# Reciprocal square roots in nine steps for eleven, and a shorter key scale, in an eight-core layer kernel

**Profiler page.** The page is one execution under the profiler, slowest core; times in us unless marked ns, Lnnn a source line. Parts: engine busy times, 40 slices in busy tenths (PEclk is TensorE's granted clock), DMA queues, the critical chain, the costliest instruction groups (busy, mean ns, idle before and its releaser), DMA issues. The chain is left out here.

```text
span 384.2 us, 7052 instructions; the slowest of 8 cores (374.8 to 384.2 us)
## 1 busy us (share of the span) xinstructions
PE 329.8 (86%) x2670; PEld 279.3 (73%) x2670; DVE 275.3 (72%) x693; ACT 205.3 (53%) x533; POOL 167.8 (44%) x216
## 2 busy tenths in 40 slices
PE   5988875858679889999899988889999879499996
PEld 5766764634578559878788966669889778379996
DVE  1366778899986898588787799785792946925913
ACT  0471576639547643168783986651035769324524
POOL 3002085773688881192211688952000044503914
PEclk9899998899969995599999999995567999879999
DMA  7901031003321220004004011125000197000000
GB/s 133 333 23 56 3 109 55 0 1 109 126 95 49 84 90 2 4 0 165 0 1 165 1 57 55 56 76 202 2 2 1 54 342 302 2 0 3 0 3 27
DMA packets 8242, 26.78 MB, mean 70 GB/s; under 512 B 1680, under 2 KB 2320, under 8 KB 7696
## 3 DMA queue, kind: packets, MB, share of 16 engines
q1 hardware_dynamic: 8064, 26.06, 19.5%
q10 hardware_dynamic: 144, 0.26, 0.8%
HBM read 26.06 MB, written 0.26 MB: 69 GB/s over the span
## 5 line engine op out<-in xcount | busy, mean ns | idle before, releaser
L1276 DVE SCALAR_TENSOR_TENSOR cbuf<-bank,taps,cbuf 128x254 f32<-128x254 f32 (+2 forms) x192 | 75.9, 474 | 14.7 <-ACT cbuf L943 14.6
L570 PE MATMUL bank<-xT,wraw 128*128 128x256 f32 x192 | 46.0, 386 | 6.9 <-DVE cbuf L1276 6.8
L570 PEld LDWEIGHTS bank<-xT,wraw 128*128 128x128 f32 x192 | 35.0, 190 | 15.8 <-DVE cbuf L1276 7.5
L549 POOL TENSOR_TENSOR lane_T<-lane_T,lane_p 128x31 f32<-128x31 f32 (+15 forms) x62 | 36.5, 588 | 4.9
L546 POOL TENSOR_TENSOR lane_p<-diag_u,lane_T 128x31 f32<-128x31 f32 (+15 forms) x62 | 31.3, 505 | 10.8 <-DVE diag_u L1338 6.1
L943 ACT ACTIVATE cbuf<-bank,taps 128x256 f32<-128x256 f32 x64 | 26.0, 479 | 14.6 <-PE bank L570 14.6
L570 PE MATMUL bank<-goT,wo 128*128 128x256 f32 x128 | 30.8, 396 | 1.5 <-ACT goT L943 1.5
L570 PEld LDWEIGHTS bank<-goT,wo 128*128 128x128 f32 x128 | 24.9, 198 | 6.2 <-issue 2.7
L405 POOL TENSOR_TENSOR wg_l<-wg_s,wg_h 128x2048 fp32r<-128x2048 f32 x1 | 4.5, 4532 | 50.8 <-ACT wg_h L943 50.8
L505 POOL TENSOR_TENSOR V<-upto_t,g_hi 128x512 fp32r<-128x512 f32 x16 | 16.6, 1040 | 16.6 <-PE bank L570 16.6
L570 PE MATMUL bank<-kq 128*128 128x256 f32 x64 | 20.0, 454 | 4.1 <-DVE Bm L1304 4.1
(11 more groups left out here) (247 smaller groups left out, 915.8 us busy)
## 6 DMA issues: line engine op xcount, KB each, us to landing
wraw<-in_pieces SPq DMA_DIRECT2D x24, 512.0 KB, 3.5
wo<-in_wo SPq DMA_DIRECT2D x8, 512.0 KB, 4.6
wg_s<-in_wg SPq DMA_DIRECT2D x1, 1024.0 KB, 6.8
wu_s<-in_wu SPq DMA_DIRECT2D x1, 1024.0 KB, 10.9
bgu_s<-in_bgu SPq DMA_DIRECT2D x1, 1024.0 KB, 8.4
wd_s<-in_wd SPq DMA_DIRECT2D x1, 1024.0 KB, 11.1
qg_s<-in_qg SPq DMA_DIRECT2D x1, 768.0 KB, 5.8
qu_s<-in_qu SPq DMA_DIRECT2D x1, 768.0 KB, 8.4
```

Source lines behind the costliest of these rows:

```text
L549: pool.tensor_tensor(rows, rows, prod, ALU.add).then_inc(d_solve.sem, 1)
L570: return pe.matmul(out_, lhsT, rhs, start=start, stop=stop)
L1276: i = dve.scalar_tensor_tensor(out=whole[:, h].rearrange("p (b t) -> p b t", b=NB)[:, :, back:S], in0=before[:, h].rearrange("p (b t) -> p ...
```

**Starting point.**

- time, median of 3: 383.07 us
- profiled execution, its own time: 386.0 us
- its span on the slowest core (core 6): 384.2 us
- spans of the other cores: 374.8 to 381.4 us
- mean granted TensorE clock, by core: 0.902 to 0.914
- TensorE matmul, busy: 329.8 us (86%)
- VectorE, busy: 275.3 us (72%) in 693 operations
- ScalarE, busy: 205.3 us (53%)
- GpSimd, busy: 167.8 us (44%)
- granted clock, 257 to 295 us: 0.60
- granted clock, 343 to 384 us: 1.00

**Reference program.**

```python
def _l2norm(x, eps=1e-06):
    return x * jax.lax.rsqrt(jnp.sum(x * x, axis=-1, keepdims=True) + eps)
...
q, k = _l2norm(q), _l2norm(k)
k_beta = k * beta[..., None]
A = jnp.tril(-(k_beta @ jnp.swapaxes(k, -1, -2)) * decay, -1)
T = jax.scipy.linalg.solve_triangular(eye - A, jnp.broadcast_to(eye, A.shape), lower=True)
...
```

**Change tried.**

`rsqrt` had a seed by the integer trick (two operations) and three Newton steps of three operations. It now has the seed, one third-order step of four operations that leaves the result without its factor 0.375, and one Newton step of three that takes the factor in. The callers' constants carry the factor. The masks add eps as the diagonal is read, and one operation writes both signs of the key scale, from a `beta` that is stored with both signs.

```diff
+CUBIC = 0.375
-        FAC = 4
+        FAC = 2
-        NEWT = 11
+        NEWT = 9
...
-                dve.tensor_scalar(beta[:], for_heads[0], 0.5, 0.5, ALU.mult, ALU.add).then_inc(gates, 1)
+                dve.tensor_scalar(beta[:, 0], for_heads[0], 0.5, 0.5, ALU.mult, ALU.add).then_inc(gates, 1)
+                dve.tensor_scalar(beta[:, 1], for_heads[0], -0.5, -0.5, ALU.mult, ALU.add)
...
             def rsqrt(y, v, t, steps, first):
...
-                for k in range(3):
-                    steps.wait(dve, n)
-                    dve.tensor_tensor(t, y, y, ALU.mult).then_inc(steps.sem, 1)
-                    steps.wait(dve, n + 1)
-                    dve.scalar_tensor_tensor(out=t, in0=t, scalar=-0.5, in1=v, op0=ALU.mult, op1=ALU.mult).then_inc(steps.sem, 1)
-                    steps.wait(dve, n + 2)
-                    dve.scalar_tensor_tensor(out=y, in0=t, scalar=1.5, in1=y, op0=ALU.add, op1=ALU.mult).then_inc(steps.sem, 1)
-                    n += 3
+                dve.tensor_tensor(t, y, y, ALU.mult).then_inc(steps.sem, 1)
+                steps.wait(dve, n + 2)
+                dve.tensor_tensor(t, t, v, ALU.mult).then_inc(steps.sem, 1)
+                steps.wait(dve, n + 3)
+                dve.scalar_tensor_tensor(out=t, in0=t, scalar=-10.0 / 3.0, in1=t, op0=ALU.add, op1=ALU.mult).then_inc(steps.sem, 1)
+                steps.wait(dve, n + 4)
+                dve.scalar_tensor_tensor(out=y, in0=t, scalar=5.0, in1=y, op0=ALU.add, op1=ALU.mult).then_inc(steps.sem, 1)
+                steps.wait(dve, n + 5)
+                dve.tensor_tensor(t, y, y, ALU.mult).then_inc(steps.sem, 1)
+                steps.wait(dve, n + 6)
+                dve.scalar_tensor_tensor(out=t, in0=t, scalar=-0.5 * CUBIC * CUBIC, in1=v, op0=ALU.mult, op1=ALU.mult).then_inc(steps.sem, 1)
+                steps.wait(dve, n + 7)
+                dve.scalar_tensor_tensor(out=y, in0=t, scalar=1.5, in1=y, op0=ALU.add, op1=ALU.mult).then_inc(steps.sem, 1)
...
             def masks(m):
...
-                                             op0=ALU.mult, op1=ALU.mult, accum_out=ksum[:, G * m + n:G * m + n + 1]).then_inc(d_kd.sem, 1)
+                                             op0=ALU.add, op1=ALU.mult, accum_out=ksum[:, G * m + n:G * m + n + 1]).then_inc(d_kd.sem, 1)
                 d_kd.wait(dve, G * m + G)
-                dve.tensor_scalar(ksum[:, pairs], ksum[:, pairs], EPS, None, ALU.add).then_inc(d_fac.sem, 1)
-                d_fac.wait(dve, FAC * m + 1)
                 dve.reciprocal(krec[:, pairs], ksum[:, pairs]).then_inc(d_fac.sem, 1)
                 seen(m, 0)
-                d_fac.wait(dve, FAC * m + 2)
-                dve.tensor_tensor(cpos[:, pairs], beta[:, KG * m:KG * m + KG].rearrange("p k b h -> p (k b) h"),
-                                  krec[:, pairs].rearrange("p (b h) -> p b h", h=1).broadcast_to([P, G, HH]), ALU.mult).then_inc(d_fac.sem, 1)
-                d_fac.wait(dve, FAC * m + 3)
-                dve.tensor_scalar(cneg[:, pairs], cpos[:, pairs], -1.0, None, ALU.mult).then_inc(d_fac.sem, 1)
-                d_fac.wait(dve, FAC * m + 4)
+                d_fac.wait(dve, FAC * m + 1)
+                dve.tensor_tensor(csign[:, :, pairs], beta[:, :, KG * m:KG * m + KG].rearrange("p a k b h -> p a (k b) h"),
+                                  krec[:, pairs].rearrange("p (a b h) -> p a b h", a=1, h=1).broadcast_to([P, 2, G, HH]), ALU.mult).then_inc(d_fac.sem, 1)
+                d_fac.wait(dve, FAC * m + 2)
                 inverted(m, 0)
```

More of the change, by code:

```diff
@@ L161, in build @@
         own = tile(top, "own", [P, 1])
-        beta = tile(top, "beta", [P, NK, NB, HH])
+        beta = tile(top, "beta", [P, 2, NK, NB, HH])
         gdec = tile(top, "gdec", [P, NK, NB, HH])
@@ L174, in build @@
         knorm = tile(top, "knorm", [P, GROUPS * G])
-        cpos = tile(top, "cpos", [P, GROUPS * G, HH])
-        cneg = tile(top, "cneg", [P, GROUPS * G, HH])
+        csign = tile(top, "csign", [P, 2, GROUPS * G, HH])
+        cpos, cneg = csign[:, 0], csign[:, 1]
         so = tile(top, "so", [P, GROUPS * UG])
@@ L1253, in rsqrt @@
                 dve.tensor_scalar(y.bitcast(I32), t.bitcast(I32), -1.0, RSQRT_SEED, ALU.mult, ALU.add).then_inc(steps.sem, 1)
-                n += 2
-                for k in range(3):
-                    steps.wait(dve, n)
-                    dve.tensor_tensor(t, y, y, ALU.mult).then_inc(steps.sem, 1)
-                    steps.wait(dve, n + 1)
-                    dve.scalar_tensor_tensor(out=t, in0=t, scalar=-0.5, in1=v, op0=ALU.mult, op1=ALU.mult).then_inc(steps.sem, 1)
-                    steps.wait(dve, n + 2)
-                    dve.scalar_tensor_tensor(out=y, in0=t, scalar=1.5, in1=y, op0=ALU.add, op1=ALU.mult).then_inc(steps.sem, 1)
-                    n += 3
+                n += 1
+                steps.wait(dve, n + 1)
+                dve.tensor_tensor(t, y, y, ALU.mult).then_inc(steps.sem, 1)
[11 more added lines that the diff above has]
+                dve.scalar_tensor_tensor(out=y, in0=t, scalar=1.5, in1=y, op0=ALU.add, op1=ALU.mult).then_inc(steps.sem, 1)
             def convolve(kind, n):
@@ L1286, in factors @@
                 d_ss.wait(dve, m + 1)
-                dve.tensor_scalar(qeps[:, G * m:G * m + G], small[:, G * m:G * m + G], EPS * DK, EPS * EPS * DK, ALU.mult, ALU.add).then_inc(d_ss_read.sem, 1)
+                dve.tensor_scalar(qeps[:, G * m:G * m + G], small[:, G * m:G * m + G], EPS * DK / (CUBIC * CUBIC), EPS * EPS * DK / (CUBIC * CUBIC), ALU.mult, ALU.add).then_inc(d_ss_read.sem, 1)
             def key_products(m):
@@ L1314, in masks @@
                     d_gk.wait(dve, 2 * m + n // 2 + 1)
-                    dve.scalar_tensor_tensor(out=att[:, m % ATT_SLOTS, UG - G + n, :], in0=key_products(m)[n // 2][:, n % 2, 0, :], scalar=1.0, in1=ident[:],
-                                             op0=ALU.mult, op1=ALU.mult, accum_out=ksum[:, G * m + n:G * m + n + 1]).then_inc(d_kd.sem, 1)
+                    dve.scalar_tensor_tensor(out=att[:, m % ATT_SLOTS, UG - G + n, :], in0=key_products(m)[n // 2][:, n % 2, 0, :], scalar=EPS, in1=ident[:],
+                                             op0=ALU.add, op1=ALU.mult, accum_out=ksum[:, G * m + n:G * m + n + 1]).then_inc(d_kd.sem, 1)
                 d_kd.wait(dve, G * m + G)
-                dve.tensor_scalar(ksum[:, pairs], ksum[:, pairs], EPS, None, ALU.add).then_inc(d_fac.sem, 1)
-                d_fac.wait(dve, FAC * m + 1)
                 dve.reciprocal(krec[:, pairs], ksum[:, pairs]).then_inc(d_fac.sem, 1)
                 seen(m, 0)
+                d_fac.wait(dve, FAC * m + 1)
+                dve.tensor_tensor(csign[:, :, pairs], beta[:, :, KG * m:KG * m + KG].rearrange("p a k b h -> p a (k b) h"),
+                                  krec[:, pairs].rearrange("p (a b h) -> p a b h", a=1, h=1).broadcast_to([P, 2, G, HH]), ALU.mult).then_inc(d_fac.sem, 1)
                 d_fac.wait(dve, FAC * m + 2)
-                dve.tensor_tensor(cpos[:, pairs], beta[:, KG * m:KG * m + KG].rearrange("p k b h -> p (k b) h"),
-                                  krec[:, pairs].rearrange("p (b h) -> p b h", h=1).broadcast_to([P, G, HH]), ALU.mult).then_inc(d_fac.sem, 1)
-                d_fac.wait(dve, FAC * m + 3)
-                dve.tensor_scalar(cneg[:, pairs], cpos[:, pairs], -1.0, None, ALU.mult).then_inc(d_fac.sem, 1)
-                d_fac.wait(dve, FAC * m + 4)
                 inverted(m, 0)
@@ L1349, in key_norms @@
                 d_knewt.wait(dve, NEWT * (step + 1))
-                dve.tensor_tensor(knorm[:, pairs], nt[:, 0, :], ksum[:, pairs], ALU.mult).then_inc(d_knorm.sem, 1)
+                dve.scalar_tensor_tensor(out=knorm[:, pairs], in0=nt[:, 0, :], scalar=CUBIC, in1=ksum[:, pairs], op0=ALU.mult, op1=ALU.mult).then_inc(d_knorm.sem, 1)
             def spread(step):
@@ L1376, in out_norms @@
                 dve.scalar_tensor_tensor(out=v.rearrange("p (b h) -> p b h", h=HH),
-                                         in0=so[:, units].rearrange("p (b h) -> p b h", h=HH), scalar=1.0 / DV,
+                                         in0=so[:, units].rearrange("p (b h) -> p b h", h=HH), scalar=1.0 / (CUBIC * CUBIC * DV),
                                          in1=qeps[:, G * m:G * m + G].rearrange("p (b h) -> p b h", h=1).broadcast_to([P, G, HH]),
```

**Outcome.** Run time went down by 3.1%.

The kernel after took 371.7 us (median of four runs, 369.9 to 377.46), the kernel before beside it 382.69 us; by the ratio of the comparable runs, 0.9694 (95% interval 0.9641 to 0.9748), that is 11.7 us less (9.6 to 13.7). One of the four runs, the 377.46, had a lower granted clock on one half of the chip and is not in the ratio. Forecast were 6.3 us less, 376.8 us, in a range from 372.0 to 381.0.

The account below looks back on a forecast made before the run. The prediction took VectorE's short chains to be held by GpSimd's operations, with TensorE waiting for the last gate. Savings of 4.4 + 0.4 + 1.5 = 6.3 us took 383.1 to 376.8 us, range 372.0 to 381.0.

Parts of the forecast that it names:

- Nine steps end just ahead of the wd split: Last gate: nine root steps from 327.87 end near 329.7, before GpSimd's split at 329.75; all cores expected to escape.
- TensorE's 4.4 us wait goes: Last gate: TensorE's longest wait there disappears, saving 4.4 us and no more, since work is still queued ahead.
- Masks 6 and 7, two gates and the second key norm give 1.5 us: Ahead of GpSimd's second lane solve: about 2 us of steps removed, 1.5 us counted because waits absorb part.
- Gate 4 gives 0.4 us: Gate 4, also in the chain of waits: its root loses two steps, saving 0.4 us.
- The danger that a fuller TensorE is granted less clock: Split still catches root; less idle TensorE gets 0.60 clock some 8 us more: about 386 us; slower by over 1%: 0.05.

**Why the prediction came out too small.**

The main cause of the measured 11.7 us (ratio 0.9694, 0.9641 to 0.9748) is that in the last output gate the reciprocal root now ends before GpSimd begins the low part of its split of the wd weights, one operation of 4.5 us. In the kernel before an operation of that root stood for 4.4 to 4.5 us on each of the eight cores until the split had ended, TensorE waited for it, and then worked at a lower clock. The stretch from the gate to the next residual sum took 16.35 us and takes 9.58 us, 6.8 us less. With the split alone moved behind the root, and no VectorE operation removed, the same stretch fell by 6.3 us and the whole kernel from 384.45 to 379.69 us (ratio 0.9876, 0.983 to 0.9922).

- *Nine steps end just ahead of the wd split, on all cores, because the gate before is shorter too.* Right. The split begins 2.30 to 2.33 us after the root's first operand is ready, on every core (before: 1.49 to 2.03), and the last of nine steps starts at 1.65. At the 1.49 to 1.56 us that four cores had before, nine steps would have been late, so the earlier end of GpSimd's operation ahead of it, the split of the bgu weights, was needed there; that part is read from the traces and was not run by itself. With five operations of no use, 1.0 us, put ahead of the new root, six cores were caught again and lost 5.8 to 7.4 us.
- *TensorE's 4.4 us wait goes, and no more than that, because its queued work comes first.* This step failed: the term of 4.4 us measured 6.8 us. The wait went, and the work behind it became shorter as well, which the term left out. In standing idle for 4.4 us TensorE's granted clock fell from 1.00 to 0.50, 1.2 GHz, and eight transposes and a projection behind it took 2.15 and 5.11 us instead of 1.20 and 3.69 in the kernel after. With 18 useless matmuls in the wait, and the gate as late as it was, the stretch took 14.38 us for 16.35: 2.0 us is the price of the clock. With the split moved behind the root it took 10.04 us, another 4.3 us for the wait. The last 0.5 us, down to 9.58, lie in the gate itself: two steps fewer, and a first operation held for 0.7 us instead of 1.1 to 1.5. The forecast thought of the clock only as a danger.
- *Masks 6 and 7, two gates and the second key norm give 1.5 us ahead of the second lane solve; the masks of the first step are not counted.* What was counted held: that stretch lost 1.95 us. What was left out, without a reason, is the second step that failed: the first four masks and the first key norm gave 3.55 us, which stayed in full through the first lane solve (the profiled execution, 1.3 us ahead at the first mask, was 4.8 us ahead when the lanes were filled and 5.0 us when they came back). VectorE runs almost without a pause from the first mask to the first lanes (26.5 of 30 us between 60 and 90 us), so removed operations count there. And they were not worth 0.17 us: beside GpSimd's operations of 1.04 to 1.09 us, the eps addition and the negation took 3.74 us in four masks, 0.47 us each. With the new masks alone, on the old root, that stretch was 2.8 us shorter, and the kernel 5.2 us faster (379.62 for 384.45 us; 3.5 to 6.9 us), though in its profiled execution two of the eight cores had escaped the split as well.
- *Gate 4 gives 0.4 us.* From gate 4's start to gate 5's the mean went from 6.16 to 5.76 us, 0.4 us. Whether that reached the end is not shown: the whole stretch from the second lanes to gate 7 lost 0.5 us, and kernels with the same code up to there differ in it by up to 0.9 us.
- *The danger that a fuller TensorE is granted less clock.* Not seen: the mean granted clock of the cores was 0.912 to 0.925 for 0.902 to 0.914, and the last stretch, from the residual sum to the end, took 39.53 us for 39.55.

Put right, the sum is 6.8 us at the last gate, 3.55 us in the first masks and norm, 1.95 and 0.5 us in between: 12.8 us in the profiled executions, for 11.7 us in the ratio. The two parts alone gave 8.3 us (the root) and 5.2 us (the masks), 13.5 us together, with intervals of 6.9 to 9.8 and 3.5 to 6.9 us; they overlap where the masks alone let some cores escape the split.

The holds themselves are as the Trainium skill has them in "SBUF — State Buffer", section "Who interferes with whom": a VectorE instruction that reads two operands from SBUF and a GpSimd instruction that reads SBUF exclude each other, as do one in a two-port mode and GpSimd, and the second to come waits for the first to end. The trace agrees: the root's step with two SBUF operands took 4.39 us until the split ended, and the gating step, with a PSUM operand and one SBUF tile, took its usual 2.16 us for eight while the split ran. That an idle TensorE falls back to the lower of two clock levels is stated by the Trainium skill in "TensorE: Matmul & The Clock Gate", section "What's actually happening". The trace agrees: the granted clock was 0.50 after 4.4 us of idleness, and 1.00 in the same place when the wait was filled.

**What to carry to other kernels.**

A tiny VectorE operation cost 0.17 us here, or as much as was left of the GpSimd operation that it ran into, so look at the longest single instance of a group, find what ran on GpSimd in that moment, and ask whether the change shifts it past that edge; moving the GpSimd operation does the same with no arithmetic changed. When a wait of TensorE is long enough that the granted clock has fallen behind it, price the wait with the slow work that follows, not alone. And count the removed operations in every stretch where their engine runs without pause, at the durations that they have in that stretch.

**What was not expected of the hardware.**

- The hold is decided by hundredths of a microsecond: root steps that started 0.07 us (the new masks on the old root) and 0.02 us (the new root with five operations of no use ahead of it) ahead of the GpSimd split took 0.17 us; one that started 0.01 us after the split (the latter kernel, another core) took 4.51 us.
- It goes the other way as well: in the kernel before, GpSimd's bgu split took 5.93 us where VectorE's wu split was running (321.14 to 323.42) when it began at 321.88, and 4.39 us of that came after the wu split's end.
- With one kernel, the eight cores can fall on both sides of such an edge in the same execution: with the new masks on the old root, six were caught and two were not, and the stretch from the last gate to the residual sum took 15.6 to 17.1 us on the former and 9.6 to 9.7 us on the latter.
